# One 128-wide expert layer of a long one-core kernel: router and experts as one stream, the shared expert's activation by tanh, its products a chunk ahead

### What is the reference?

```python
xf = x.reshape(-1, C)                        # 4096 tokens x 128
tf = broadcast(t_emb[:, None, :])            # one condition row for the 128 tokens of a batch element
shared = silu(xf @ w1) * (xf @ w3) @ w2      # hidden width 256
s = sigmoid(concatenate([xf, tf]) @ router_W)     # 8 experts
_, topk_idx = top_k(s + router_bias, 2)
gates = s_sel / (s_sel.sum() + 1e-9)         # 1/2 where the sum is not over 1e-9
h = gelu(einsum('nc,ech->enh', xf, W1e))     # 8 experts, hidden width 128
y = einsum('enh,ehc->enc', h, W2e)
return (shared + einsum('ne,enc->nc', combine, y)) / 3
```

### Which lines change?

The two stages become one. The logits' product is one pass over the 32 tiles into one bank, and the condition's part is a single closing product: the condition's logits (one small product) are spread on a diagonal mask by VectorE and multiplied by a matrix of ones. Silu(v) is written as v/2 (1 + tanh(v/2)), with the half put into w2. The shared expert's gate and up products of chunk c+1 are issued after experts 3 and 5 of chunk c, its tanh after the Gelu of experts 4 and 6, its two VectorE operations after the additions of experts 4 and 6. Its second product goes straight into the turned sum, in two products of 512 columns, and the sum's turn (plain products by the identity, four of 128) is issued after expert 1 of the next chunk; the first chunk's shared work is issued beside the router's VectorE chain. Chunks run with two accumulators, in a loop of two.

```diff
-def expert_stage(core, name, k, ne, gates, hidden, out_rhs, depth, rows_of, b2=None, shared=None, finish=None,
-                 next_load=None, setup=None, n_hidden=None):
...
-def layer3_gates(core):
...
-def layer3_experts(core):
...
 def layer3_cond2(core):
-    w = core.pack(7)
-    extra, gate_fn, act_fn, pe_first = layer3_gates(core)
-    router_stage(core, "route3", 7, core.x, 8, lambda b: w("rW"), gate_fn, core.gate(8), extra=extra, act_fn=act_fn,
-                 pe_first=pe_first)
-    setup, hidden, shared, finish = layer3_experts(core)
-    expert_stage(core, "experts3", 7, 8, core.gate(8), hidden, lambda e, f, lo, n: w("W2e", e * P, P), 1,
-                 lambda e: (e, 0, P), shared=shared, finish=finish, setup=setup, n_hidden=8)
+    nc, w, ps, const = core.nc, core.pack(7), core.ps, core.const
+    NE = 8
+    OUT, SUM, ROUTE, GATE, UP = 2, 4, 5, 6, 7
+    gates = core.gate(NE)
+    with stage_scope(nc) as ctx:
+        sb = lambda n, shape: ctx.enter_context(nc.sbuf_tensor(f"cond2_{n}", shape, F32))
+        sem = lambda n: nc.alloc_semaphore("cond2_" + n)
+        ones, own = sb("ones", [NB, P]), sb("cond_by_batch", [NB, NB, NE])
+        lg, work, hot, hot2 = (sb(n, [P, NB, NE]) for n in ("scores", "work", "hot", "hot2"))
+        best, low, root = sb("best", [P, NB]), sb("low", [P, NB]), sb("root", [P, 1])
+        w2 = sb("w2_half", [P, 2 * P])
+        th = sb("shared_tanh", [P, 2, CHUNK])
+        up = sb("shared", [P, 2, 2, CHUNK])
+        hs = sb("hidden", [P, 2, CHUNK])
+        acc = sb("acc", [P, 2, 4, P])
+        g = sb("gate", [P, 2, 4, NE])
+        s = {n: sem(n) for n in ["ones_ready", "cond_done", "own_ready", "w2_ready", "root_ready", "logits_done",
+                                 "scores_ready", "route", "gates_ready", "g_ready", "shared_done", "tanh_ready",
+                                 "gated", "up_ready", "h_done", "h_ready", "y_done", "y_added", "sum_done", "stored"]}
+        block = ctx.enter_context(nc.Block())
+        def chunks(eng, one):
+            one(0, 0, True, False)
+            with eng.Fori(0, NCHUNK // 2 - 1) as i:
+                one(i * 2 + 1, 1, False, False)
+                one(i * 2 + 2, 0, False, False)
+            one(NCHUNK - 1, 1, False, True)
+        def chunk(c):
+            return core.x[:, tok(c * CHUNK, CHUNK)]
+        @block.gpsimd
+        def _(pool):
+            pool.memset(ones[:, :], 1.0).then_inc(s["ones_ready"], 1)
+            pool.wait_ge(s["gates_ready"], 1)
+            def one(c, p, first, last):
+                past(pool, s["y_added"], (c - 1) * NE)
+                pool.tensor_copy(g[:, p, :, :], gates[:, bass.ds(c * 4, 4), :]).then_inc(s["g_ready"], 1)
+            chunks(pool, one)
+        @block.tensor
+        def _(pe):
+            wait_pack(pe, core, 7)
+            def route():
+                pe.matmul(ps[0:NB, GATE, 0:NE], const("cond"), w("rT"), start=True, stop=True).then_inc(
+                    s["cond_done"], 1)
+                for t in range(NB):
+                    pe.matmul(ps[:, ROUTE, t * NE:(t + 1) * NE], core.x[:, t * P:(t + 1) * P], w("rW"),
+                              start=(t == 0), stop=False, skip_group_check=True)
+                pe.wait_ge(s["own_ready"], 1)
+                pe.wait_ge(s["ones_ready"], 1)
+                pe.matmul(ps[:, ROUTE, 0:NB * NE], ones[:, :], own[:, :, :].rearrange("p b e -> p (b e)"), start=False,
+                          stop=True, skip_group_check=True).then_inc(s["logits_done"], 1)
+            def shared(c, f):
+                past(pe, s["up_ready"], c * 2 + f)
+                pe.matmul(ps[:, GATE, :], w("w1", f * P, P), chunk(c), start=True, stop=True)
+                pe.matmul(ps[:, UP, :], w("w3", f * P, P), chunk(c), start=True, stop=True).then_inc(
+                    s["shared_done"], 1)
+            def hidden(c, e):
+                past(pe, s["h_ready"], c * NE + (e - 1))
+                pe.matmul(ps[:, e % 2, :], w("W1e", e * P, P), chunk(c), start=True, stop=True).then_inc(
+                    s["h_done"], 1)
+            def output(c, e):
+                past(pe, s["y_added"], c * NE + (e - 1))
+                pe.wait_ge(s["h_ready"], c * NE + (e + 1))
+                for t in range(4):
+                    last = pe.matmul(ps[:, OUT + e % 2, t * P:(t + 1) * P], hs[:, e % 2, t * P:(t + 1) * P],
+                                     w("W2e", e * P, P), start=True, stop=True)
+                last.then_inc(s["y_done"], 1)
+            def total(c, p):
+                pe.wait_ge(s["up_ready"], c * 2 + 2)
+                past(pe, s["stored"], c)
+                for f in range(2):
+                    pe.matmul(ps[:, SUM, :], w2[:, f * P:(f + 1) * P], up[:, p, f, :], start=(f == 0), stop=False,
+                              skip_group_check=True)
+                pe.wait_ge(s["y_added"], c * NE + NE)
+                for t in range(4):
+                    last = pe.matmul(ps[:, SUM, t * P:(t + 1) * P], acc[:, p, t, :], const("ident"), start=False,
+                                     stop=True, skip_group_check=True)
+                last.then_inc(s["sum_done"], 1)
+            def one(c, p, first, last):
+                for e in range(NE):
+                    if e + 1 < NE:
+                        hidden(c, e + 1)
+                    elif not last:
+                        hidden(c + 1, 0)
+                    output(c, e)
+                    if e == 1 and not first:
+                        total(c - 1, 1 - p)
+                    if e in (3, 5) and not last:
+                        shared(c + 1, e // 2 - 1)
+                if last:
+                    total(c, p)
+            route()
+            pe.wait_ge(s["w2_ready"], 1)
+            shared(0, 0)
+            hidden(0, 0)
+            shared(0, 1)
+            chunks(pe, one)
+        @block.scalar
+        def _(act):
+            wait_pack(act, core, 7)
+            act.activation(root[:, :], const("eps5"), ACT.Sigmoid).then_inc(s["root_ready"], 1)
+            act.wait_ge(s["logits_done"], 1)
+            act.activation(lg[:, :, :], ps[:, ROUTE, 0:NB * NE].rearrange("p (t e) -> p t e", e=NE),
+                           ACT.Sigmoid).then_inc(s["scores_ready"], 1)
+            def shared_tanh(c, f):
+                act.wait_ge(s["shared_done"], c * 2 + (f + 1))
+                past(act, s["up_ready"], c * 2 + (f - 1))
+                act.activation(th[:, f, :], ps[:, GATE, :], ACT.Tanh, scale=0.5).then_inc(s["tanh_ready"], 1)
+            def gelu(c, e):
+                act.wait_ge(s["h_done"], c * NE + (e + 1))
+                past(act, s["y_done"], c * NE + (e - 1))
+                act.activation(hs[:, e % 2, :], ps[:, e % 2, :], ACT.Gelu).then_inc(s["h_ready"], 1)
+            def one(c, p, first, last):
+                for e in range(1 if first else 0, NE):
+                    gelu(c, e)
+                    if e in (4, 6) and not last:
+                        shared_tanh(c + 1, e // 2 - 2)
+            shared_tanh(0, 0)
+            gelu(0, 0)
+            shared_tanh(0, 1)
+            chunks(act, one)
+        @block.vector
+        def _(dve):
+            wait_pack(dve, core, 7)
+            dve.tensor_scalar(w2[:, :], w("w2"), 0.5, None, ALU.mult).then_inc(s["w2_ready"], 1)
+            dve.wait_ge(s["cond_done"], 1)
+            dve.tensor_tensor(own[:, :, :], ps[0:NB, GATE, 0:NE].unsqueeze(1).broadcast_to([NB, NB, NE]),
+                              const("ident", 0, NB, rows=NB).unsqueeze(2).broadcast_to([NB, NB, NE]), ALU.mult).then_inc(
+                s["own_ready"], 1)
+            def gate_up(c, p, f):
+                dve.wait_ge(s["tanh_ready"], c * 2 + (f + 1))
+                dve.scalar_tensor_tensor(out=th[:, f, :], in0=th[:, f, :], scalar=1.0, in1=ps[:, GATE, :], op0=ALU.add,
+                                         op1=ALU.mult).then_inc(s["gated"], 1)
+                dve.wait_ge(s["gated"], c * 2 + (f + 1))
+                past(dve, s["sum_done"], c - 1)
+                dve.tensor_tensor(up[:, p, f, :], th[:, f, :], ps[:, UP, :], ALU.mult).then_inc(s["up_ready"], 1)
+            def route():
+                link = Chain(dve, s["route"])
+                bc = lambda t: t[:, :].unsqueeze(2).broadcast_to([P, NB, NE])
+                tie = const("tie8")
+                dve.wait_ge(s["scores_ready"], 1)
+                link(dve.tensor_tensor(work[:, :, :], lg[:, :, :], w("rbias").unsqueeze(1).broadcast_to([P, NB, NE]),
+                                       ALU.add))
+                pick_first_best(dve, link, work[:, :, :], tie, NE, best[:, :], hot[:, :, :])
+                gate_up(0, 0, 0)
+                link(dve.scalar_tensor_tensor(out=work[:, :, :], in0=hot[:, :, :], scalar=-1.0e30, in1=work[:, :, :],
+                                              op0=ALU.mult, op1=ALU.add))
+                pick_first_best(dve, link, work[:, :, :], tie, NE, best[:, :], hot2[:, :, :])
+                gate_up(0, 0, 1)
```

(109 more changed lines are left out.)

### What does the profiler show before the change?

How to read it: one execution, slowest core, us unless ns; L and a number is a source line. 1 busy time by engine, 2 the same in 40 slices (tenths; PEclk the granted TensorE clock), 3 DMA queues, 4 the chain that set the end, 5 groups by cost and what they waited for, 6 DMA issues and landing times. The chain is left out here.

```text
span 4411.4 us, 117415 instructions
## 1 busy us (share of the span) xinstructions
PE 4147.6 (94%) x40972; PEld 2940.1 (67%) x40972; DVE 2430.0 (55%) x7458; ACT 1882.8 (43%) x4863; POOL 778.4 (18%) x3244
## 2 busy tenths in 40 slices
PE   6998999999999999999899998999998897889999
PEld 4555777777787555554555887887876555556666
DVE  5775665455554788886455444666666563431111
ACT  4343443333332566565333222666665452333333
POOL 1111221000000577774121000111111210000000
PEclk9999999999999999999899998999999997989999
DMA  1000000000000000000000000000000100000000
GB/s 56 0 0 26 1 0 1 27 0 0 0 0 11 1 2 2 1 1 1 35 0 3 0 0 1 3 3 3 3 3 2 55 0 1 0 1 6 3 5 8
DMA packets 4093, 28.99 MB, mean 7 GB/s; under 512 B 432, under 2 KB 944, under 8 KB 2352
## 3 DMA queue, kind: packets, MB, share of 16 engines
q1 hardware_dynamic: 3776, 24.97, 1.5%
HBM read 22.87 MB, written 2.10 MB: 6 GB/s over the span
## 5 line engine op out<-in xcount | busy, mean ns | idle before, releaser
L604 DVE TENSOR_REDUCE cells_row_max<-banks 128x4 f32<-128x512 f32 x384 | 238.3, 682 | 163.1 <-PE banks L397 163.1
L2613 ACT ACTIVATE experts_hidden<-banks,weights 128x512 f32<-128x512 f32 x256 | 175.8, 687 | 263.6 <-PE banks L2555 262.0
L761 PE MATMUL banks<-clock_fill 128*128 128x512 bf16 x900 | 274.6, 392 | 1.2 <-PEq L101 1.2
L2563 PEld LDWEIGHTS banks<-weights,experts_hidden 128*128 128x128 f32 x2048 | 238.6, 192 | 30.1 <-issue 30.1
L2555 PE MATMUL banks<-act_a,weights 128*128 (+1 forms) x512 | 245.8, 611 | 11.0 <-PEq L101 10.6
L2633 DVE SCALAR_TENSOR_TENSOR experts_acc<-banks,experts_gate,experts_acc 128x128 f32<-128x128 f32 x224 | 63.1, 344 | 348.3 <-PE banks L2563 348.3
L541 ACT ACTIVATE cells_probs<-banks 128x512 f32<-128x512 f32 x384 | 198.3, 603 | 97.6 <-PE banks L437 90.4
L2563 PE MATMUL banks<-weights,experts_hidden 128*128 128x128 f32 x2048 | 238.8, 274 | 0.0
L604 DVE TENSOR_REDUCE attn_row_max<-banks 128x4 f32<-128x512 f32 x256 | 158.8, 682 | 134.6 <-PE banks L397 134.6
L1582 ACT ACTIVATE wave_hidden_turned<-banks,weights 128x128 f32<-128x128 f32 x512 | 206.6, 460 | 35.2 <-PE banks L1526 32.2
L2831 ACT ACTIVATE lin_context_turned<-banks 128x256 f32<-128x256 f32 x128 | 49.1, 384 | 402.7 <-PE banks L2783 402.7
(11 more groups left out here) (541 smaller groups left out, 10163.9 us busy)
## 6 DMA issues: line engine op xcount, KB each, us to landing
weights<-in_p SPq DMA_DIRECT2D x1, 2894.5 KB, 17.0
weights<-in_p SPq DMA_DIRECT2D x1, 2894.0 KB, 9.2
weights<-in_p SPq DMA_DIRECT2D x2, 1396.0 KB, 7.1
x_res<-in_x SPq DMA_DIRECT2D x1, 2048.0 KB, 14.9
out_x<-x_res SPq DMA_DIRECT2D x8, 256.0 KB, 2.0
weights<-in_p SPq DMA_DIRECT2D x1, 1836.0 KB, 10.8
weights<-in_p SPq DMA_DIRECT2D x1, 1835.5 KB, 6.8
weights<-in_p SPq DMA_DIRECT2D x1, 1344.5 KB, 9.8
```

The lines of the kernel that those rows point to most:

```text
L604: dve.tensor_reduce(mt[:, 4 * g:4 * g + 4], bank, AX_X, ALU.max).then_inc(s["max_ready"], 1)
L761: pe.matmul(core.ps[:, bank, :], core.fill[:, 0:P], core.fill[:, :], start=True, stop=True)
L2563: last = pe.matmul(ps[:, OUT + e % 2, t * P:(t + 1) * P], hs[:, e % 2 * DEPTH + f, t * P:(t + 1) * P], w("W2", (e * DEPTH + f) * P, P), st ...
L2613: act.activation(hs[:, e % 2 * DEPTH + f, :], ps[:, f % 2, :], ACT.Gelu, bias=w("b1", j, 1)).then_inc(s["h_ready"], 1)
```

### How long did it take before?

| what | value |
|---|---|
| time, median of 3 runs | 4419.1 us (4418.45 to 4420.76) |
| the profiled execution: own time, span | 4413.25 us, 4411.4 us |
| busy in the span: TensorE, VectorE, ScalarE | 94%, 55%, 43% |
| mean granted TensorE clock | 0.974 of full speed |
| router stage, start of its TensorE work to that of the expert stage | 3655.9 to 3694.3 us |
| expert stage, first product to the end of the last store | 3694.3 to 3890.0 us |
| table loads of ScalarE at the Silu and the Gelu of the block (L2392, L2413) | 8 and 8, of 1283 ns |
| table loads at L1582, the Gelu (512 of them) of a stage whose other functions are Tanh | 1 |
| mean of one: Silu or Gelu on 128x512, gate product on VectorE (L2399) | 597 ns, 691 ns |
| granted clock, 3655 to 3695 us, and 3720 to 3883 us | 0.50 and 1.00 |

### Faster or slower?

Change in run time: -1.1%.

| | before | after |
|---|---|---|
| time, median | 4419.81 us | 4370.93 us |
| ratio | | 0.989, 95% interval 0.9872 to 0.9907 |
| span of the profiled execution | 4411.4 us | 4366.7 us |
| the block: end of the stage ahead to the end of the block's last store | 238.7 us | 194.6 us |
| end of the block to the end of the span | 521.4 us | 521.0 us |

A forecast was written before the change was run, and what follows sets the result against it. TensorE was taken to bound the expert stage, with removable waits in every chunk. Six middle chunks 18.3, the last chunk 6, and router through chunk 0 20.7 sum to 45 us: 4374 us, range 4363 to 4386.

The forecast's parts named there:

- the earlier start: Router: without the 5.03 us wait for the condition's copy, TensorE starts 3.7 us earlier.
- the halved products: Router: with half the small products, TensorE works 13.7 instead of 27.4 us.
- the closing product: Router: the added product for the condition's part costs TensorE 1 us.
- The work term: Expert stage: output groups 14.0, shared products 3.4, second shared products 1.7, turn 0.9; 20.05 us a chunk.
- The wait term: Expert stage: second shared half awaits the first's VectorE work, 2.9 us against 1.75 of other TensorE work; 1.15 us waiting.
- The last chunk: Expert stage's end: without shared work for a next chunk, about 19.2 instead of 25.2 us, gaining 6.
- the gain up to the end of chunk 0: Router through chunk 0: ends near 3698.6 instead of 3719.3 us, 20.7 us earlier.
- some slow clock: Start of chunk 0: some slow clock is included in its forecast end near 3698.6 us, without its own figure.
- The way to the other side: Expert stage: different Tanh and Gelu tables could take back 51 us, ending at 4425 us; no chance of its own given.

### Why was the prediction right, and where its terms were off?

**The main cause.** The kernel became 48.9 us faster by the medians (4419.81 to 4370.93, ratio 0.989, interval 0.9872 to 0.9907). The changed block is 44.1 us shorter in the traces, 238.7 to 194.6 us, and the rest of the kernel differs by 0.6. Two things made it. The router's logits are ready 16.0 us earlier after the block's start (32.1 to 16.1 us): half of the small products are gone, and TensorE no longer waits for GpSimd's copy of the condition. The experts' stream then runs nearly without waits of TensorE: of 20.9 us of waiting in the six middle chunks, 4.7 are left, and a chunk takes 21.1 instead of 24.2 us. That makes 18.8 us in these six, 5.8 in the last chunk and 3.5 in the first.

**The router.** The prediction put 3.7 us on the earlier start and 13.7 on the halved products, less 1 us for the closing product: 16.4. Measured: 16.0, since the closing product and the condition's own small product cost 1.4 us. With the new logits alone in the kernel before, the block became 15.8 us shorter and the kernel 7 to 17 us faster. So the router's part holds by itself.

**The middle chunks.** The prediction added up what TensorE has to do in a chunk, 20.05 us, and found one wait that must stay, 1.15 us: 21.2 us a chunk, six chunks 18.3 us shorter. Measured: 21.1 us and 18.8. The work term is confirmed by a run without that wait: with the second half of the shared products issued one expert later, a chunk takes 20.06 us. The wait term was a little too large, 0.94 instead of 1.15 us, because VectorE's additions and the operation behind them overlap by some 0.1 us and the hand-overs are shorter than allowed for. Its cause, the two VectorE operations behind expert 4's additions, is shown by the same run: one expert step later they are done and the wait is gone.

**The last chunk.** Predicted 19.2 us, measured 19.4; the gain of 6 us came out as 5.8.

**Chunk 0.** The term that was furthest off is the gain up to the end of chunk 0: predicted 20.7 us, measured 19.5 (16.0 in the router and 3.5 behind it). The prediction had the gates at about 3680 us and the end of chunk 0 at 3698.6; in the trace they are at 3681.1 and 3699.7. So the stretch behind the gates took the 18.6 us that were forecast, and the miss lies ahead of them: 0.4 us in the router, the rest in the chain that makes the gates. The prediction had added 3 us for the first chunk's shared work to this chain of VectorE, the price of that work alone. In the trace the chain, from the scores to the gates, grew from 9.95 to 13.9 us, as VectorE also had to wait 1.30 us for the first tanh:

```profile
3671.62 0.69 DVE L3159 SCALAR_TENSOR_TENSOR cond_shared_tanh<-cond_shared_tanh,banks 128x512 f32<-128x512 f32 x1 [1.30 <-ACT cond_shared_tanh L3129]
...
3680.67 0.42 DVE L3188 TENSOR_TENSOR gates<-gates,cond_hot 128x256 f32<-128x256 f32 x1
```

The restart behind the gates was slow: from 3682.5 to 3688.6 us the granted clock was 0.50. The prediction counted some slow clock in, without a figure of its own, so the 18.6 us do not confirm that share of it. With Silu in place of tanh in the new order the restart ran at 1.00, and the stretch from it to the end of chunk 0's last output group took 14.6 instead of 17.1 us; by that the slow clock cost some 2.6 us. The row of the table by windows, with the clock in the third column from the end:

```profile
3682.50:3688.60 6.10, 6.01 (x19) 4.58 (x20) 2.78 (x11) 0.60 (x1) 0.00 (x0) 0.50 0.00 0
```

**The table loads.** The prediction names the Silu's table loads among the things that TensorE waits for, but its sum has no term for the 15 of 16 loads that tanh takes out of the block; it counts waits of TensorE. That was right. With tanh in place of Silu alone, in the old order, the kernel became 0.23% slower (0.13 to 0.34%), and a chunk took 25.3 instead of 24.25 us: the load before the Silu was on the path, but tanh needs another VectorE operation in the same chain. With Silu put back into the new order, a chunk took 21.9 us, 0.8 more than with tanh. So the swap to tanh is worth less than 1 us a chunk in the new order, and costs 1.0 us a chunk in the old one. The Trainium skill, "ScalarE: Activation LUTs", section "What ACT_TABLE_LOAD costs", gives about 2.66 us for every switch to another set, of which 1283 ns are the load. By that figure, as an estimate, the 15 switches that went are 39.9 us, most of the gain. This case's traces do not agree: with Silu in the new order, a switch takes 1.31 us from the end of the Silu to the start of the Gelu (3760.43 to 3761.74), and the 0.8 us that four loads cost a chunk show that most of it does not reach TensorE.

**The way to the other side.** The prediction's strongest rival was that Tanh and Gelu use different tables, and that each of 16 detours (two loads and a tanh) holds TensorE for 3.16 us, 51 us in all. The trace after shows no load between them in the chunks. With Silu in place of tanh in the new order, where the loads come back, the price also proved far too high: with two swaps in each chunk the chunks got 0.8 us longer, not 6.3. One swap, in part, took the place of a wait that was there anyway, and the other's first load ran while TensorE was still making the products.

**What the order is worth.** Two parts of the new order were taken back one by one. The shared work of the next chunk put together at the chunk's end instead of spread over it: block 210.0 instead of 194.6 us. The turn of the sum issued in its own chunk: a chunk 0.36 us longer. The old wait of 1.5 us before the turn is thus mostly filled by the two shared products that now stand in front of it, and only to a small part avoided by putting the turn off. The spread of the shared work is the larger part of the stream's gain: 2.0 of 3.1 us a chunk by the waits. What the two accumulators alone are worth was not tried.

### What carries over to other kernels?

Add up what the bounding engine must do in one pass of the loop, and list its waits from the table of waits: the difference from the measured period is what a new order can give, here 24.25 against 20.05 us. Then look for the wait that the new order must keep (a second half that needs the first half's result) and compare its chain with the work that stands in between. When work is put into another engine's chain, count also what that chain will then wait for: here VectorE waited 1.30 us for a tanh in the middle of the chain that makes the gates. Don't price a function swap by its table loads: find out first whether a load stands in the chain that releases the bounding engine, and what the replacement adds to that chain.

### What did the runs show of the hardware?

A table load need not wait for the data of its function. With Silu in place of tanh in the new order, the load at 3762.84 us ran 2.5 us ahead of its function, which waited for TensorE until 3765.30; the load at 3758.53 started only when its function's products were there. The kernel's text has no instruction for either load. What decides which of them waits was not tried.

The granted clock does not follow from the length of the last wait alone. Behind the same 3.16 us wait for the gates, TensorE went on at 0.50, its lower level, for 6.1 us with the change, and at 1.00 where the shared work was put at the chunk's end. There, behind waits of 2.21 us that are alike in every chunk, the mean clock over the next 3 us was 0.50 to 0.57 in three chunks and 1.00 in the others. Each of these three falls cost 1.4 to 1.7 us. What decides it was not tried.
